# First four output tiles of a graph layer grown together, a tile of support rows at a time, between the steps of a softmax over nodes

**Trace summary.** How to read it: one execution, slowest core, us unless ns; L and a number is a source line. 1 busy time by engine, 2 the same in 40 slices (tenths; PEclk the granted TensorE clock), 3 DMA queues, 4 the chain that set the end, 5 groups by cost and what they waited for, 6 DMA issues and landing times.

```text
span 331.6 us, 5436 instructions
## 1 busy us (share of the span) xinstructions
PE 293.4 (88%) x2091; PEld 224.2 (68%) x2091; DVE 231.0 (70%) x479; ACT 142.6 (43%) x253; POOL 13.9 (4%) x32
## 2 busy tenths in 40 slices
PE   0989969879999958998989999999994499999994
PEld 0967758667878724547658888888873388877672
DVE  5799999699999797606076677777756335336565
ACT  0545313323442346205044566666654357543332
POOL 4080000000000001000000000000000000000000
PEclk9999979979999979999999999999997599999999
DMA  7940012657999964689200000000000530001222
GB/s 240 374 149 14 0 27 50 110 108 149 154 154 152 148 61 92 155 245 313 86 2 0 0 2 1 0 0 3 0 0 0 191 127 0 2 0 63 82 80 87
DMA packets 43945, 28.37 MB, mean 86 GB/s; under 512 B 34644, under 2 KB 36079, under 8 KB 43919
## 3 DMA queue, kind: packets, MB, share of 16 engines
q1 hardware_dynamic: 42095, 26.45, 35.0%
q10 hardware_dynamic: 1344, 1.18, 1.2%
q0 software_dynamic: 480, 0.39, 0.5%
HBM read 19.20 MB, written 8.81 MB: 84 GB/s over the span
## 4 chain that ended last, share of the span: by engine, by line
PE 71%; DVE 20%; ACT 3%; issue 3%; DMA 2%; SPq 0%; DVEq 0%; ACTq 0%
PE bank L775 9%; PE bank L586 9%; PE bank L798 8%; PE bank L688 7%; PE bank L690 7%; PE bank L689 7%; PE bank L642 5%; PE bank L569 4%; DVE hot_space L1148 2%; DVE stats L1032 2%; PE bank L629 1%; PE bank L738 1%; PE bank L737 1%; PE bank L736 1%; PE bank L795 1%
## 5 line engine op out<-in xcount | busy, mean ns | idle before, releaser
L688 PE MATMUL bank<-sup_hi,a_hi 128*128 128x512 f32 x100 | 39.9, 399 | 0.5 <-DVE a_lo L1291 0.5
L690 PE MATMUL bank<-sup_hi,a_lo 128*128 128x512 f32 x100 | 39.0, 390 | 0.0
L689 PE MATMUL bank<-sup_lo,a_hi 128*128 128x512 f32 x100 | 38.9, 389 | 0.0
L809 ACT COPY stage<-bank 125x500 f32<-125x500 f32 x25 | 14.5, 580 | 43.0 <-PE bank L569 38.7
L569 PEld LDWEIGHTS bank<-hot_space 128*128 128x128 bf16 x750 | 21.7, 97 | 11.3 <-issue 11.1
L569 PE MATMUL bank<-hot_space 128*128 128x50 bf16 x750 | 23.6, 185 | 5.1 <-DVE hot_space L1148 5.1
L1148 DVE TENSOR_TENSOR hot_space<-hot_space,wgt_b 128x1500 bf16<-128x1500 bf16 x25 | 23.3, 931 | 0.0
L688 PEld LDWEIGHTS bank<-sup_hi,a_hi 128*128 128x128 f32 x100 | 18.8, 188 | 4.5 <-issue 0.9
L919 ACT CAST a_hi<-adj_space 128x1280 fp32r<-128x1280 f32 x9 | 11.4, 1267 | 23.8 <-PE bank L738 23.5
L690 PEld LDWEIGHTS bank<-sup_hi,a_lo 128*128 128x128 f32 x100 | 18.8, 188 | 4.0
L689 PEld LDWEIGHTS bank<-sup_lo,a_hi 128*128 128x128 f32 x100 | 18.8, 188 | 3.6
(11 more groups left out here) (254 smaller groups left out, 635.1 us busy)
## 6 DMA issues: line engine op xcount, KB each, us to landing
adj_space<-adjacency SPq DMA_DIRECT2D x9, 625.0 KB, 6.4
adjacency<-stage SPq DMA_DIRECT2D x25, 218.8 KB
x_sb<-in_x SPq DMA_DIRECT2D x10, 256.0 KB, 7.7
out_y<-x_a SPq DMA_DIRECT2D x7, 256.0 KB
w_in_t<-in_w_in_turned ACTq DMA_DIRECT2D x1, 1024.0 KB, 7.8
adj_space<-in_L_gnn_weight SPq DMA_DIRECT2D x4, 256.0 KB, 7.5
adj_space<-in_L_mix_W_out SPq DMA_DIRECT2D x1, 1024.0 KB, 8.1
w_in_sb<-in_L_mix_W_in SPq DMA_DIRECT2D x1, 1024.0 KB, 7.8
```

The costliest lines, as they stand in the source:

```text
L688: mm(pt(("out", m))[:], hi, sup_hi[:, k, :], start=(k == 0), stop=False)
L689: mm(pt(("out", m))[:], hi, sup_lo[:, k, :], start=False, stop=False)
L690: mm(pt(("out", m))[:], lo, sup_hi[:, k, :], start=False, stop=False)
L809: cp(out_ap, in_ap).then_inc(drained[turn[use][0]], 1)
```

**Starting point.**

| what | value |
| --- | --- |
| median of three runs | 335.86 us |
| the profiled execution's own time, and its span | 333.37 us, 331.6 us |
| TensorE matmul busy | 293.4 us (88%) |
| VectorE, ScalarE busy | 231.0 us (70%), 142.6 us (43%) |
| the chain that ended last, by engine | PE 71%, DVE 20%, ACT 3% |
| TensorE waiting for one-hot tiles (L569), three times | 5.1 us |
| TensorE waiting for the turned q's softmax (L577), three times | 3.8 us |
| TensorE's waits at the start of `kxn` (L642), before `mid_t` (L700) and for `z` (L736) | 1.6, 1.3 and 0.7 us |

**Task.**

```python
xn = layernorm(x)                                     # 1250 x 512
support = xn @ gnn_weight
gnn = segment_sum(support[src] * edge_weight[:, None], dst) + gnn_bias   # 21250 edges
x_mid = xn @ W_in + b_in                              # 8 heads of 64
q = softmax(x_mid @ Wq, axis=slices)
k = softmax(x_mid @ Wk, axis=nodes)                   # the softmax over nodes
v = x_mid @ Wv
mix = (q @ (k.T @ v)) @ W_out + b_out
x = x + gnn + mix                                     # "out" tiles of 128 nodes
x = x + experts(layernorm(x))
```

**Change tried.** Fourteen lots instead of 21 are made in the loop over node tiles (two a step), and eleven behind it. The first four `out` tiles are held in four PSUM banks at once and grown by `first_outs(k)`: for one tile k of support rows, 12 matmuls, three for each of the four tiles. `first_outs(0)` stands ahead of `kxn`, 1 and 2 behind it, 3 behind `mid_t`, and 4 to 9 behind `z`, with the remaining lots spread between. ScalarE and VectorE round 512 columns of one row tile for each (`round_rows`, `rest_rows`) into seven slots that lie in places already free. Tiles 4 to 9 go as before. The first four tiles end one behind the other, and `turn_x2` of tile 0 to 8 comes later, in the order of `TURNS`. Reading `AT` tiles 8 and 9 waits for the last lots. The path for lists with edges outside the windows moves behind the first 14 lots and is not taken for this input.

```diff
--- before.py
+++ after.py
@@ -58,19 +58,24 @@
...
-    SLOTS = [0, 0, 0] * 3 + [1, 1, 1] * (T - 3) + [1, 1, 1, 1, 0, 0]
...
+    SLOTS = [0, 0, 0] * 3 + [1, 0, 1] * (T - 3) + [1] * 11
+    LOTS_BEFORE = sum(SLOTS[:3 * T])
+
+    G = 4
     K_PARTS = [(0, 3), (3, 6), (6, T)]
     assert sum(SLOTS) == NG and SLOTS[0] == SLOTS[1] == 0
 
...
@@ -308,7 +314,18 @@
...
+        ROW_SLOT = [0, 1, 2, 3, 4, 5, 6, 3, 5, 6]
...
@@ -373,42 +390,54 @@
...
+            def send_lots(lots, source):
+                for g in lots:
+                    wait_drained(sp, ("adj", g))
+                    for a, b in STAGE_PARTS:
+                        sp.dma_start(adj_blocks[g * Q:g * Q + Q, a:b].rearrange("b q l -> q b l"),
+                                     stage[a:b, g % 3]).then_inc(S(f"adj_out{g % 3}"), 16)
+                    for k in rows_read(g):
+                        if k == FREE:
+                            wait_filled(sp, ("qk", T - 1))
+                        if k > FREE:
+                            sp.wait_ge(S("at_pad"), 2)
+                        for i in range(3):
+                            if g - 2 - i >= 0:
+                                sp.wait_ge(S(f"adj_out{i}"), 32 * ((g - 2 - i) // 3 + 1))
+                        sp.dma_start(AT[:, k, 0:N], source(k, P)).then_inc(S(f"adj_in{k}"), 16)
+
...
+            send_lots(range(LOTS_BEFORE, NG), of_whole)
+            for k in READ_LATE:
+                rows = min(P, N - P * k)
+                lots = (P * k + rows - 1) // (RB * Q) + 1
+                for i in range(3):
+                    sp.wait_ge(S(f"adj_out{i}"), 32 * ((lots + 2 - i) // 3))
+                sp.dma_start(AT[0:rows, k, 0:N], of_whole(k, rows)).then_inc(S(f"adj_in{k}"), 16)
...
@@ -623,16 +653,42 @@
...
-            adj_signal(slot_groups(3 * T))
             wait_free(pe, "k_max_b")
             pe.wait_ge(S("k_diag"), 2)
             end(mm(pt("k_max_b")[:, 0:2 * P], ones[:], k_diag[:].rearrange("p h n -> p (h n)"),
                    start=True, stop=True), "k_max_b")
-            adj_signal(slot_groups(3 * T + 1))
+            adj_signal(slot_groups(3 * T))
+
+            def first_outs(k):
+                pe.wait_ge(S("rows_lo"), k + 1)
+                wait_drained(pe, ("support", k))
+                hi, lo = rows_hi[ROW_SLOT[k]], rows_lo[ROW_SLOT[k]]
+                for m in range(G):
+                    if k == 0:
+                        wait_free(pe, ("out", m))
+                    cols = slice(P * m, P * m + P)
+                    mm(pt(("out", m))[:], hi[:, cols], sup_hi[:, k, :], start=(k == 0), stop=False)
+                    mm(pt(("out", m))[:], hi[:, cols], sup_lo[:, k, :], start=False, stop=False)
+                    last = mm(pt(("out", m))[:], lo[:, cols], sup_hi[:, k, :], start=False, stop=False)
+                last.then_inc(S("rows_done"), 1)
+
+            first_outs(0)
+            LOTS_IN = {(0, 2): 1, (0, 6): 2, (1, 1): 3, (1, 4): 4, (1, 7): 5, (1, 9): 6}
             for h in range(2):
                 wait_free(pe, ("kxn", h))
                 for t in range(T):
@@ -643,8 +699,8 @@
                               start=(t == 0), stop=(t == T - 1))
                     if t == T - 1:
                         end(last, ("kxn", h))
-                    if t % (T // 2) == T // 2 - 1:
-                        adj_signal(slot_groups(3 * T + 2 + 2 * h + t // (T // 2)))
+                    if (h, t) in LOTS_IN:
+                        adj_signal(slot_groups(3 * T + LOTS_IN[h, t]))
...
+            first_outs(1)
             turn_kxn(0)
...
-            wait_free(pe, ("out", 0))
+            first_outs(2)
+            adj_signal(slot_groups(3 * T + 7))
             wait_free(pe, "mid_t")
...
-            out_rows(0, range(T))
+            adj_signal(slot_groups(3 * T + 8))
+            first_outs(3)
 
...
+            adj_signal(slot_groups(3 * T + 9))
+            adj_signal(slot_groups(3 * T + 10))
+            for k in range(4, T):
+                first_outs(k)
+
+            def out_rows(m):
+                hi_lo = [(a_hi[m % 2], sup_hi), (a_hi[m % 2], sup_lo), (a_lo[m % 2], sup_hi)]
+                for k in range(T):
+                    for i, (a, sup) in enumerate(hi_lo):
+                        mm(pt(("out", m))[:], a[:, k, :], sup[:, k, :], start=(k == 0 and i == 0), stop=False)
 
...
-            for m in range(T + 1):
-                if m < T:
-                    if m:
-                        wait_free(pe, ("out", m))
-                        pe.wait_ge(S("a_lo"), T + m)
-                        out_rows(m, range(T))
-                    pe.wait_ge(S("q_lo"), m + 1)
-                    for h in range(2):
-                        if m == 0:
-                            wait_drained(pe, ("z", h))
-                        mm(pt(("out", m))[:], q_hi[:, m % 2, h, :], z_hi[:, h, :], start=False, stop=False)
-                        mm(pt(("out", m))[:], q_hi[:, m % 2, h, :], z_lo[h][:], start=False, stop=False)
-                        last = mm(pt(("out", m))[:], q_lo[:, m % 2, h, :], z_hi[:, h, :], start=False, stop=(h == 1))
-                    end(last, ("out", m))
-                if m >= 1:
-                    turn_x2(m - 1)
-
+            TURNS = {G: [0], G + 1: [1, 2], G + 2: [3, 4], G + 3: [5, 6], G + 4: [7], G + 5: [8]}
+            for m in range(T):
+                if m >= G:
+                    wait_free(pe, ("out", m))
+                    pe.wait_ge(S("a_lo"), m - G + 1)
+                    out_rows(m)
+                pe.wait_ge(S("q_lo"), m + 1)
+                for h in range(2):
+                    if m == 0:
+                        wait_drained(pe, ("z", h))
+                    q, rest = q_hi[q_slot(m)], q_lo[q_slot(m)]
+                    mm(pt(("out", m))[:], q[:, h, :], z_hi[:, h, :], start=False, stop=False)
+                    mm(pt(("out", m))[:], q[:, h, :], z_lo[h][:], start=False, stop=False)
+                    last = mm(pt(("out", m))[:], rest[:, h, :], z_hi[:, h, :], start=False, stop=(h == 1))
+                end(last, ("out", m))
+                for turned in TURNS.get(m, []):
+                    turn_x2(turned)
+            turn_x2(T - 1)
 
             wait_free(pe, "score_max")
...
@@ -891,55 +937,89 @@
             for p in range(C):
                 drain(("w_vo", p), w_vo[:, p, :], pt(("w_vo", p))[:])
             groups(3 * T)
-            groups(3 * T + 1)
+
+            def round_rows(k):
+                if k == 0:
+                    act.wait_ge(S("rows_whole"), 1)
+                    wait_filled(act, ("qk", T - 1))
+                if k == 1:
+                    wait_filled(act, ("w_vo", C - 1))
+                if k == 3:
+                    wait_filled(act, ("kxn", 1))
+                if k == 5:
+                    wait_filled(act, "mid_t")
+                if k >= 7:
+                    act.wait_ge(S("rows_done"), {7: 4, 8: 6, 9: 7}[k])
+                act.wait_ge(S(f"adj_in{k}"), 16)
+                cp(rows_hi[ROW_SLOT[k]][:], AT[:, k, 0:G * P]).then_inc(S("rows_hi"), 1)
+
+            def round_q(m):
+                if m == 0:
+                    wait_drained(act, ("q_t", T - 1))
+                if m == 2:
+                    act.wait_ge(S(f"adj_in{T - 1}"), 16)
+                if m >= G:
+                    wait_filled(act, ("out", m - 2 if m >= G + 2 else m - G))
+                cp(q_hi[q_slot(m)][:], q_t[:, :, P * m:P * m + P]).then_inc(S("q_hi"), 1)
+
+            def round_a(m):
+                if m == G:
+                    act.wait_ge(S("rows_done"), 8)
+                elif m == G + 1:
+                    act.wait_ge(S("rows_done"), T)
+                else:
+                    wait_filled(act, ("out", m - 2))
+                cp(a_hi[m % 2][:], AT[:, :, P * m:P * m + P]).then_inc(S("a_hi"), 1)
+
+            round_rows(0)
...
+            round_rows(1)
             for h in range(2):
-                for k in range(2):
-                    groups(3 * T + 2 + 2 * h + k)
+                for k in (1, 2) if h == 0 else (3, 4, 5, 6):
+                    groups(3 * T + k)
+                if h == 0:
+                    round_rows(2)
...
+            round_rows(3)
+            round_rows(4)
+            groups(3 * T + 7)
             round_q(0)
-            round_a(1)
             round_q(1)
+            groups(3 * T + 8)
+            round_rows(5)
+            round_rows(6)
             for h in range(2):
                 wait_filled(act, ("z", h))
                 cp(z_hi[:, h, :], pt(("z", h))[:]).then_inc(S("z_hi"), 1)
+            groups(3 * T + 9)
+            groups(3 * T + 10)
+            for k in range(7, T):
+                round_rows(k)
+            round_a(G)
+            round_q(2)
+            round_q(3)
+            ROUNDED = {0: [G + 1], **{m: [m + 2] for m in range(G, T - 2)}}
+            ROUNDED_Q = {0: [G], 1: [G + 1], **{m: [m + 2] for m in range(G, T - 2)}}
```

(163 more changed lines are left out.)

110 lines of the change are left out of this document (35 added, 75 removed).

**Estimate beforehand.** The prediction took TensorE to bound the kernel, with unchanged matmuls. Terms of 5 and 4 us off and 6, 3 and 8 us on, less some overlap, made it about 4 us slower: 340 us, between 331 and 348.

**Effect.** Change in run time: +3.8%.

The changed kernel takes 348.32 us (median of four runs, 345.15 to 349.16) against 335.55 us for the kernel before; the ratio is 1.0381, 95% interval 1.0337 to 1.0424: slower by 12.8 us. Some executions take over 1.5% longer than the fastest of the same kernel and count as slow; every ratio is of the others alone, so the median beside it need not give it. The two traces that are compared here are of executions of 333.37 and 349.16 us; their spans are 331.6 and 347.4 us, 15.8 us apart.

A forecast was written before the change was run, and what follows sets the result against it.

The forecast's parts named there:

- TensorE's work is the same, so only its idle time changes the result: Whole kernel: TensorE's matmuls are the same before and after, so time changes only by idle stretches removed or made.
- 5 us of idle time go out of the loop over node tiles: Loop over node tiles: one lot less a step gives VectorE about 2 us of slack; 5 us of idle go.
- 4 us of short waits at kxn, mid_t and z are filled: At kxn, mid_t and z: the grown tiles fill the earlier short waits, about 4 us off.
- 6 us of new waits for one-hot tiles, the sum and the first rounded rows: Behind the loop: VectorE, making 11 lots of about 2 us each, becomes the limit; 6 us of new waits.
- 3 us for reading the last rows: Two last row tiles: readable only once the last lots, now behind z, reach HBM; about 3 us more.
- A wait of some 8 us ahead of tile 6: Behind the grown tiles: VectorE reaches a_lo of tile 6 after five chains, so TensorE waits some 8 us.
- Less some overlap: 4 us: The sum: 5 and 4 us off, 6, 3 and 8 on, less some overlap, about 4 us slower.
- The other side, chains of 4 us without the table loads: Behind the grown tiles: lots hide, VectorE's chains take 4 us each, only savings remain, 328 us; faster by over 2% 0.13.

**Why the prediction missed: the direction held, the size did not.**

The forecast was 340 us, 331 to 348, and the kernel took 348.32, 12.8 us more than before instead of 4.

**The main cause.** Growing four output tiles together makes them end within some 4 us (195.3 to 199.4 us), and behind every finished tile VectorE and ScalarE have a serial chain (residual, statistics, square root, normalisation, score, exponential, pooling) of about 5.8 us. Before, a finished tile came every 8.67 us and the chain fitted in between. Now the chains of the four tiles and of the fifth stand ahead of what TensorE needs next, the low part of the adjacency for tile 6 and the lows of tile 0 that free a PSUM bank. TensorE stood 9.3 us between tiles 5 and 6, and ran the next 35 matmuls at a mean granted clock of 0.78. From the first residual to the last the kernel needed 68.5 us where TensorE's own work allowed 57.0: 11.5 us lost, 9.3 of them idle and 2.2 in slower matmuls, out of the 15.8 us between the two traces. With VectorE's wide operations behind those four tiles cut to 32 of 512 columns, the wait fell from 9.3 to 3.3 us, the 68.5 us became 62.2, and the changed kernel came level with the one before (ratio 0.9996, 0.9902 to 1.0090, from 1.0381 without the cut, in other runs); the same cut in the kernel before won only 0.7%.

Step by step:

- *TensorE's work is the same, so only its idle time changes the result.* The work is the same, 2091 matmuls; but of the 15.8 us between the two traces 10.5 us are idle time and 5.3 us are the same matmuls at a lower clock. The forecast had no term for a lower clock. It shows in the 35 matmuls after the long wait, and in the eight of `w_vo` behind the moved branch, which took 6.44 us instead of 4.92 (granted clock 0.56 in this stretch, 0.72 before). It does not follow every wait: after the 2.65 us for the last lot its 30 matmuls took 0.91 us, as elsewhere.
- *5 us of idle time go out of the loop over node tiles.* This step failed. The forecast compared a step of 9.4 us with one of 8.8 us and took the difference for waiting. The rows said otherwise: the first had 123 matmuls and TensorE busy throughout, the second 119, because the last step has no next tile to transpose. With one lot less a step takes 8.0 to 9.1 us, which gives back about the 0.77 us that the lot takes later, and the long step, 13.7 us before, took 14.1 us. TensorE's waits for one-hot tiles in the loop were 5.2 us before and 5.7 us after. The six steps from 51.7 us on (to 111.5 us before, to 108.6 us now) fell from 59.8 to 56.9 us, 2.9 us, with 6 x 0.77 = 4.6 us of lots taken out of them: nothing was won.
- *4 us of short waits at kxn, mid_t and z are filled.* Half of it: the 1.3 and 0.7 us ahead of `mid_t` and for `z` went, the wait ahead of `kxn` was 1.6 us and became 2.0 us, now ahead of the first grown rows.
- *6 us of new waits for one-hot tiles, the sum and the first rounded rows.* Somewhat oversized. Between 129 and 173 us TensorE did not stand at all; the grown rows and `kxn` covered VectorE. What came was 2.65 us for the very last lot, behind `z`, and the 2.0 us just named. The late lots are not what made this kernel slow: with them put back into the loop, and the tiles still grown, it took 348.09 us.
- *3 us for reading the last rows.* None. The last rows had landed by 189.1 us and TensorE came to them at 191.1 us.
- *A wait of some 8 us ahead of tile 6.* Right in place, cause and nearly in size: 9.3 us. What TensorE waited for last were the lows of tile 0, 1.7 us later than `a_lo`. Making `a_lo` of tiles 6 and 7 earlier moved the wait behind tile 6, 4.4 + 5.8 us, and the kernel took 350.86 us: this order did not help where the queue itself is behind.
- *Less some overlap: 4 us.* The named terms gave 8 us; the sum took 4 off for an overlap that no row showed. Without the 5 us that the loop did not give and this discount, the same sum would have been about 13 us, near the 12.8 us measured, but partly by luck: the 3 us for the last rows that never came stand there for the lower clock, which had no term. The waits as the two traces show them are 9.3 us for the long one, 3.2 more for one-hot tiles, 1.1 for the branch and 0.4 more ahead of the first rows, less the 2.0 that went and some 1.5 of small ones: 10.5 us of idle time.
- *The other side, chains of 4 us without the table loads.* They came 5.8 us apart, and the table loads had little part in it. ScalarE loads a table for the square root and one for the exponential behind most tiles, 1.28 us each. The Trainium skill (ScalarE: Activation LUTs, What ACT_TABLE_LOAD costs) gives about 1283 ns for such a load, which the trace shows, and 1380 ns of draining with it, which it does not: a load starts 0.01 us after the instruction ahead of it, and the square root 0.02 us after its load. Between the first finished tiles of the changed kernel the loads lie beside VectorE's work, and ScalarE then waits for the score or the statistics (timeline of ScalarE behind tiles 1 and 2):

```profile
203.17 1.28 ACT L867 ACT_TABLE_LOAD   x1
205.13 0.30 ACT L867 ACTIVATE fade<-neg 128x2 f32<-128x2 f32 x1 [0.69 <-DVE neg L1458]
...
206.20 1.28 ACT L1019 ACT_TABLE_LOAD   x1
208.68 0.29 ACT L1019 ACTIVATE spread<-moments,eps 128x1 f32<-128x1 f32 x1 [1.19 <-DVE moments L1445]
```

  With VectorE's operations cut to 32 columns, these two loads (L1019, L867) had the largest shares of the chain between 196 and 226 us:

```profile
by line: ACT L1019 12.8%; ACT L867 12.7%; issue 7.3%; ACT pooling L872 7.3%; PE bank L760 7.1%; DVE a_lo L1341 5.1%; ACT spread L1019 5.0%; DVE pooling L1421 4.7%; ACT a_hi L972 3.9%; PE bank L766 3.7%; ACT fade L867 3.0%; DVE pooling L1455
```

What stays open: in the 5.0 us lost ahead of the first residual stand the branch (1.1 us), `w_vo` at the lower clock (1.5) and one-hot tiles (3.2 more), with 2.0 us of short waits saved against them; none of these was tried alone. And of what the short chains won, the trace shows only 6.3 us.

**What to carry to other kernels.**

When work on one engine is regrouped so that several results end together, look at the serial chain that the other engines run behind each result: 8.4 us of VectorE's program behind a tile every 8.67 us is a full queue even where VectorE is busy for 70% of the span, and bunching the tiles turned that into a wait. Before two steps of a loop are compared, compare their instruction counts; the shorter one may simply hold less. And a long stretch of idle TensorE can cost again in the matmuls behind it: here 9.3 us idle came with 2.2 us of slower matmuls.

**What had not been expected.**

Moving seven lots behind the loop costs 3.1% when nothing is grown beside them (351.18 us), and growing the tiles costs 4.0% with the lots where they were (348.09 us), but both together cost 3.8%: the two prices do not add. The likely reason is that the grown rows fill the places where the late lots make TensorE wait: with the lots moved alone it waited 1.9 us for the sum and 3.0 us for the drained `kxn`, and in the changed kernel it had no gap between 129 and 173 us.
